# A two-mixture transformer kernel on one core: 384-column second-layer products, second-layer products moved behind the next expert's first products, sums moved ahead of splits

## The chip, the cores and the metric

The kernel runs on one core of one Trainium2 chip. Each of the core's engines works through its own list of instructions: TensorE (PE, with its weight loads shown apart as PEld), VectorE (DVE), ScalarE (ACT), GpSimd (POOL) and SyncE (SP, which issues the DMAs). They wait for one another on semaphores. The metric is the device time of one execution in microseconds (us), the median of several runs.

## The reference, cut to what matters

A tokenizer, an attention, a first mixture of experts, eight transformer layers and a second mixture follow one another over 2 x 288 = 576 tokens of width 192. The change touches the two mixtures:

```
# first mixture: 8 experts, hidden width 384, the two best of 8 count
logits = xf @ router_w.T;  probs = softmax(logits)
comb_w = probs * one_hot(top_k(probs, 2)).sum()
h = silu(xf @ gate_w[e].T) * (xf @ up_w[e].T)      # for each e
y = sum over e of (h * comb_w[:, e]) @ down_w[e].T  (+ residual)

# second mixture: 8 experts, hidden width 768, each expert's gates from one global top-k
scores = softmax(xf @ gate_weight.T).T              # 8 x 576
vals, idx = top_k(scores.reshape(-1), 2 * 576);  gate = those values, 0 elsewhere
h = gelu(xf @ w1[e] + b1[e])                        # for each e
y = sum over e of gate[e] * (h @ w2[e] + b2[e])
```

## The kernel before, in words

All experts are computed for all tokens. To keep precision at the matrix engine's fast rate, every operand is split in a high part (a copy rounded by ScalarE, "high") and a low part (value less high part, VectorE, "low"), and a product is made in passes: high x high, high x low, low x high. Weights are split in the same way, ScalarE for the high parts (lines 924, 921, 2056, 2059), VectorE for the low ones (lines 982 and 1902).

First mixture (mix_tensor, mix_scalar, mix_vector, from line 876). For each expert, PE makes six blocks of first-layer products (gate and up for three chunks of 128 hidden columns): each is 10 products of 288 columns (five_passes, line 856). Then come the second-layer products: six tiles of 96 tokens, nine products of 192 columns each (line 911), into two alternating PSUM banks. ScalarE applies silu (938), VectorE multiplies by up (997), ScalarE makes the high part (929), VectorE the low part (989), and VectorE adds each finished tile, times its routing weight, to H (1005). PE's second layer waits for the low parts of its own expert (`mid_lo`). There is one set of split weights, so VectorE splits the next expert's gate and up weights between the additions. The loops over experts are hardware loops.

Ahead of the mixture stands a norm: VectorE takes its statistics, GpSimd two small steps for the reciprocal deviation (176, 178), VectorE writes xn for six tiles (line 185), and PE turns each tile (845). Behind these two steps GpSimd's list goes on with memsets of tensors for the eight layers (layers_pool, lines 1582 to 1594), of which v_ext and qk_stack are the first; three carry a wait for the memset before. VectorE later adds m_in to H in one instruction (1029).

Second mixture (mix2_tensor, mix2_vector, from line 1920). For each expert: six blocks of ten first-layer products (856), then five token tiles (four of 128 rows, one of 64), each with six chunks of hidden columns and three products of 192 columns per chunk (line 1970). Two tiles share a PSUM bank. VectorE adds tiles to the sum H2s (2180), or ScalarE saves them for the first two experts, whose gates aren't known yet (2093, 2096). The gates come from a search in ten steps: VectorE counts (2170), PE totals the counts across partitions (total, 1977), VectorE settles a digit (2174). PE's totals stand in its list between the products. At the end VectorE adds the last expert's tiles and SyncE stores each as it is ready (1917).

Of the kernel before, what the change touches and what calls it, by code (L numbers as in the profile page):

```python
# [23 lines left out]
B = 2  # L24
D = 192
# [51 lines left out]
def build(nc, a, out):  # L77
# [8 lines left out]
    with ctx:  # L86
# [565 lines left out]
        ident_r = rb("ident_r", [TILE, TILE], F32R)  # L652
        pT = rb("pT", [128, 2, TOK])
        pT_parts = rb("pT_parts", [128, 2, 2, TOK], F32R)
        qk_w_parts = rb("qk_w_parts", [128, 2, 2, 2 * HALF], F32R)
        qk_parts = rb("qk_parts", [HALF, 2, 4, TOK], F32R)

        qk_stack = rb("qk_stack", [128, B, HEADS, 2, TOK], F32R)
        minus_max = rb("minus_max", [TILE, NT, HEADS], F32R)
        shift_rows = rb("shift_rows", [HEADS // 2, 2, TOK], F32R)  # L660
# [3 lines left out]
        oT = rb("oT", [128, 2, TOK])  # L664
        o_rec = rb("o_rec", [TILE, NT, 4])
        o_tmp = rb("o_tmp", [TILE, NT, 4, DH])

        layer_tensors.close()

# [205 lines left out]

        def mix_tensor(pe):
            turn_twice(pe, NORM_M + 1)
# [8 lines left out]
            with pe.Fori(0, E1) as e:  # L886
                pe.wait_ge(w_lo, 2 * e + 1)
                for m in range(F1C):
                    for up, signal in ((0, gate_done), (1, up_done)):
                        u = 2 * m + up  # L890
                        if u == 3 or u == 5:
                            pe.wait_ge(silu_done, e * F1C + (u - 3) // 2 + 1)
                        if u == 4:
                            pe.wait_ge(mid_ready, e * len(MIDS) + 1)
                        columns = slice(up * F1 + m * 128, up * F1 + (m + 1) * 128)
                        for b in range(B):
                            last = five_passes(bank[:, 2 * (u % 3) + b, 0:TOK], gate_up_parts, columns, b)
                        last.then_inc(signal, 1)
                pe.wait_ge(w_lo, 2 * e + 2)
                for i in range(TILES):  # L900
                    b, j = divmod(i, NT)
                    if i >= 2:
                        pe.wait_ge(m_added, e * TILES + i - 1)
                    tokens = slice(j * TILE, (j + 1) * TILE)
                    for c in range(F1C):
                        if j == 0 and c == (F1C - 1 if b == 0 else 0):
                            pe.wait_ge(mid_lo, e * len(MIDS) + F1C + b)
                        elif i == 0 and c == 0:
                            pe.wait_ge(mid_lo, e * len(MIDS) + F1C - 1)
                        for x, w in ((0, 0), (0, 1), (1, 0)):  # L910
                            last = nc.tensor.matmul(bank[0:TILE, 6 + i % 2, 0:D], hid_parts[:, x * F1C + c, b, tokens],  # L911
                                                    down_parts[:, w, c, :], start=(c == 0 and x + w == 0),
                                                    stop=(c == F1C - 1 and x == 1))
                    last.then_inc(down_done, 1)

        def mix_scalar(act):
            def weights_high(e, down):

                if down:
                    act.wait_ge(down_in, e * 16 + 16)  # L920
                    nc.scalar.activation(down_parts[:, 0, :, :], down_w[:, :, :], ACT.Copy).then_inc(w_hi, 1)
                else:
                    act.wait_ge(gate_up_in, e * 48 + 48)
                    nc.scalar.activation(gate_up_parts[:, 0, :, :], gate_up_w[:, :, :], ACT.Copy).then_inc(w_hi, 1)

            def high(e, k):
                m, b = MIDS[k]
                act.wait_ge(mid_ready, e * len(MIDS) + k + 1)
                nc.scalar.activation(hid_parts[:, m, b, :], siluT[:, m % 2, b, :], ACT.Copy).then_inc(mid_hi, 1)

            def run(e, last):
                for m in range(F1C):
                    if m >= 1:
                        high(e, m - 1)
                    act.wait_ge(gate_done, e * F1C + m + 1)
                    if m >= 2:
                        act.wait_ge(mid_lo, e * len(MIDS) + m - 1)
                    nc.scalar.activation(siluT[:, m % 2, :, :], bank[:, 2 * (2 * m % 3):2 * (2 * m % 3) + 2, 0:TOK],
                                         ACT.Silu).then_inc(silu_done, 1)
                for k in range(F1C - 1, len(MIDS)):  # L940
                    high(e, k)
                if not last:
                    act.wait_ge(up_done, e * F1C + F1C)
                    weights_high(e + 1, False)
                    act.wait_ge(down_done, e * TILES + TILES)
                    weights_high(e + 1, True)

            weights_high(0, False)
            weights_high(0, True)
            input_high(act, 1)  # L950
            act.wait_ge(exp8_in, 1)
            nc.scalar.activation(m_work[:, :, :], m_work[:, :, :], ACT.Exp).then_inc(exp8_done, 1)
            with act.Fori(0, E1 - 1) as e:
                run(e, False)
# [16 lines left out]
        def mix_vector(dve):  # L971
# [20 lines left out]
            def run(e, last):  # L992
                for k, (m, b) in enumerate(MIDS):
# [5 lines left out]
                    if m < F1C - 1:  # L999
                        low(e, k)  # L1000
# [1430 lines left out]
```

## Time and profile before

| | us |
|---|---|
| median of 3 runs (1196.39 to 1201.06) | 1197.83 |
| the profiled execution | 1197.37 |
| its span in the trace | 1195.7 |
| PE busy | 1047.1 (88%) |
| VectorE busy | 737.7 (62%) |
| ScalarE busy | 531.6 (44%) |
| GpSimd busy | 103.7 (9%) |

The span is what the profiler recorded from the first to the last instruction; 1.7 us of the execution lie around it. The first mixture lies between about 204 and 322.5 us of the span, the second between about 1031 and 1193. A busy share says how long an engine had instructions running, not whether they set the end; that is read from waits and from the chain.

### The profile page before, as it was taken

The page shows a single profiled execution, that of the slowest core. Times are in us where ns is not written, and L with a number is a line of the kernel's source. Part 1 is how long each engine was busy: PE and PEld are TensorE (multiplying, and loading weights), DVE is VectorE, ACT ScalarE, POOL GpSimd, SP SyncE. Part 2 cuts the span into 40 slices and gives each one's busy share as a digit, 9 for nine tenths or more (in the row PEclk, how much of TensorE's full clock was granted, in tenths as well). Part 3 has the DMA queues.
Part 4 walks back from the last instruction along what each step waited for, and adds up shares of the span by engine and source line. Part 5 has one row for each costly group of instructions (what it writes and reads, how often), then busy time and mean ns, then how long its engine had stood idle before and what let it go on. Part 6 is the DMA issues. An engine that isn't in the chain of part 4 may idle for free.

```text
span 1195.7 us, 20265 instructions
## 1 busy us (share of the span) xinstructions
PE 1047.1 (88%) x7257; PEld 815.0 (68%) x7257; DVE 737.7 (62%) x1760; ACT 531.6 (44%) x950; POOL 103.7 (9%) x146
## 2 busy tenths in 40 slices
PE   5888755999778999999899999989999997899998
PEld 2666524899645766667577666757666674799998
DVE  0765449666675666666656666666666664475663
ACT  0452111455215545544554554455455445555552
POOL 1001027000001010010101001010100101000000
PEclk9888755999958999999999999999999999899999
DMA  9200001222112103103112130131031030323200
GB/s 343 70 1 1 1 0 36 61 82 76 46 45 57 39 9 97 45 0 97 45 36 61 44 93 4 45 97 45 0 97 45 1 87 1 108 74 93 55 13 16
DMA packets 36937, 64.67 MB, mean 54 GB/s; under 512 B 7225, under 2 KB 22881, under 8 KB 36129
## 3 DMA queue, kind: packets, MB, share of 16 engines
q1 hardware_dynamic: 36896, 64.13, 19.0%
q8 instruction: 25, 0.41, 0.1%
q14 instruction: 16, 0.12, 0.0%
HBM read 41.78 MB, written 0.44 MB: 35 GB/s over the span
## 4 chain that ended last, share of the span: by engine, by line
PE 73%; DVE 14%; ACT 7%; issue 4%; DMA 1%; POOL 1%; ACTq 0%; SPq 0%; DVEq 0%; POOLq 0%
PE bank L687 11%; PE bank L856 9%; PE bank L1476 8%; PE bank L1427 8%; PE bank L1441 6%; PE bank L1970 6%; PE bank L1400 5%; PE bank L911 3%; ACT probs L1527 3%; PE bank L1377 2%; PE bank L1364 2%; DVE minus_max L1656 2%; PE bank L1448 2%; DVE xn L185 2%; PE bank L329 1%
## 5 line engine op out<-in xcount | busy, mean ns | idle before, releaser
L1656 DVE TENSOR_REDUCE minus_max<-bank 96x2 fp32r<-96x576 f32 x288 | 212.0, 750 | 71.3 <-PE bank L1400 69.1
L1527 ACT ACTIVATE probs<-bank 96x576 f32<-96x576 f32 x288 | 170.3, 641 | 59.6 <-PE bank L1427 57.0
L1400 PE MATMUL bank<-qk_stack 127*96 127x288 f32 x576 | 163.8, 371 | 9.3 <-DVE minus_max L1656 7.0
L1427 PE MATMUL bank<-qk_stack 128*96 128x288 f32 x576 | 122.3, 325 | 24.6 <-ACT probs L1527 23.3
L1427 PEld LDWEIGHTS bank<-qk_stack 128*96 128x96 f32 x576 | 75.2, 164 | 85.4 <-ACT probs L1527 77.1
L687 PE MATMUL bank<-xT,w 128*128 128x288 f32 x384 | 113.6, 421 | 6.8 <-ACT xT L1500 6.8
L1400 PEld LDWEIGHTS bank<-qk_stack 127*96 127x96 f32 x576 | 86.5, 169 | 47.7 <-DVE minus_max L1656 27.5
L1476 PE MATMUL bank<-w,hidT 128*96 128x192 f32 x576 | 110.1, 328 | 0.7 <-ACT hidT L1534 0.7
L1441 PE MATMUL bank<-probs,v_ext 128*32 128x288 f32 x1152 | 101.6, 426 | 1.8
L1476 PEld LDWEIGHTS bank<-w,hidT 128*96 128x96 f32 x576 | 89.2, 162 | 4.0 <-issue 2.8
L1534 ACT ACTIVATE hidT<-bank,m_cols 128x288 f32<-128x288 f32 x96 | 48.0, 500 | 83.7 <-PE bank L687 83.7
L687 PEld LDWEIGHTS bank<-xT,w 128*128 128x128 f32 x384 | 69.6, 196 | 22.8 <-issue 6.8
L856 PE MATMUL bank<-xA_parts,gate_up_parts 128*128 128x288 f32 x432 | 84.3, 305 | 0.4 <-DVE xB_parts L1889 0.4
L856 PEld LDWEIGHTS bank<-xA_parts,gate_up_parts 128*128 128x128 f32 x432 | 67.8, 196 | 0.7 <-DVE xB_parts L1889 0.5
L856 PE MATMUL bank<-xB_parts,gate_up_parts 128*128 128x288 f32 x288 | 63.3, 302 | 0.0
L1500 ACT ACTIVATE xT<-bank,m_cols 128x288 f32<-128x288 f32 (+1 forms) x32 | 17.1, 584 | 98.8 <-PE bank L1364 98.8
L1567 POOL TENSOR_TENSOR veps<-mv,eps 128x3 f32<-128x3 f32 x32 | 6.2, 195 | 592.6 <-DVE mv L1611 592.6
L2150 DVE TENSOR_TENSOR hid_low<-mid,hid_high 128x576 fp32r<-128x576 f32 (+1 forms) x61 | 37.1, 629 | 31.9 <-ACT hid_high L2065 31.5
L2085 ACT ACTIVATE mid<-bank,b_cols 128x576 f32<-128x576 f32 (+1 forms) x49 | 31.9, 665 | 47.2 <-PE bank L856 47.0
L911 PE MATMUL bank<-down_parts,hid_parts 128*96 128x192 f32 x432 | 44.3, 257 | 9.2 <-DVE hid_parts L989 8.6
L1520 ACT ACTIVATE shift_rows<-bank 6x288 fp32r<-6x288 f32 x32 | 12.5, 392 | 89.0 <-PE bank L1411 89.0
L911 PEld LDWEIGHTS bank<-down_parts,hid_parts 128*96 128x96 f32 x432 | 40.7, 162 | 12.1 <-DVE hid_parts L989 10.2
(307 smaller groups left out, 1854.1 us busy)
## 6 DMA issues: line engine op xcount, KB each, us to landing
qk_stack<-qk_parts SPq DMA_DIRECT2D x96, 216.0 KB, 3.6
w<-in_w SPq DMA_DIRECT2D x12, 576.0 KB, 6.0
w<-in_w_a SPq DMA_DIRECT2D x12, 384.0 KB, 4.8
patches<-in_patches SPq DMA_DIRECT2D x4, 1024.0 KB, 10.0
gate_up_w<-in_gate_up_a SPq DMA_DIRECT2D x8, 384.0 KB, 3.3
gate_up_w<-in_gate_up_b SPq DMA_DIRECT2D x16, 192.0 KB, 4.0
w<-in_w_b SPq DMA_DIRECT2D x16, 192.0 KB, 4.9
down_w<-in_down SPq DMA_DIRECT2D x8, 288.0 KB, 3.7
```

The lines of the kernel that those rows point to most:

```text
L687: last = nc.tensor.matmul(out_ap, lhs(c), rhs(c), start=(c == 0), stop=(c == 1))
L856: last = nc.tensor.matmul(out_ap, w, x, start=(k == 0), stop=(k == len(passes) - 1))
L911: last = nc.tensor.matmul(bank[0:TILE, 6 + i % 2, 0:D], hid_parts[:, x * F1C + c, b, tokens], down_parts[:, w, c, :], start=(c == 0 and x ...
L1400: last = nc.tensor.matmul(bank[0:TILE, 2 * (u % 2) + r, 0:TOK], qk_stack[0:SHIFT_ROW, b, 2 * g + r, 0, j * TILE:(j + 1) * TILE], qk_stack[ ...
L1427: last = nc.tensor.matmul(bank[0:TILE, 2 * (u % 2) + r, 0:TOK], qk_stack[:, b, 2 * g + r, 1, t * TILE:(t + 1) * TILE], qk_stack[:, b, 2 * ...
L1441: last = nc.tensor.matmul(bank[32 * r:32 * r + 32, 4 + quad % 2, 0:TOK], v_ext[:, b * NT + t, 4 * quad + r, :], probs[:, (2 * k + r // 2) ...
L1476: last = nc.tensor.matmul(bank[0:TILE, SIDE + j % 2, 0:D], hidT[:, c, j * TILE:(j + 1) * TILE], w2[:, c, :], start=(c == 0), stop=(c == ML ...
L1527: nc.scalar.activation(probs[0:TILE, u % 4, :, :], bank[0:TILE, 2 * (u % 2):2 * (u % 2) + 2, 0:TOK], ACT.Exp, scale=float(DH) ** -0.5).the ...
L1534: nc.scalar.activation(hidT[:, m, :], bank[:, SIDE + m % 2, 0:TOK], ACT.Gelu, bias=m_cols[:, M_B1 + m:M_B1 + m + 1]).then_inc(gelu_ready[b ...
L1656: nc.vector.tensor_reduce(minus_max[:, j, 2 * g:2 * g + 2], bank[0:TILE, 2 * (u % 2):2 * (u % 2) + 2, 0:TOK], AX.X, ALU.max, negate=True). ...
L1970: last = nc.tensor.matmul(bank[0:ROWS2[t], k, col:col + D], hid[:, t * 128:t * 128 + ROWS2[t]], parts[:, w, c, :], start=begins, stop=ends)
L2150: nc.vector.tensor_tensor(hid2_low[:, m, b, :], mid2[:, m, b, :], hid2_high[:, m, b, :].bitcast(F32), ALU.subtract).then_inc(hid2_lo, 1)
```

## The change

In the first mixture the loops over experts are written out. Two sets of split weights and of hidden parts alternate between experts, the second set in space that the layers use later (so ScalarE waits for the last second-layer product before it begins the layers). PE makes the first two blocks of expert e, then the second layer of expert e - 1, then the other four blocks of e. VectorE multiplies the first block of e, adds two tiles of e - 1, makes the low part of e's first block, and then adds the other four tiles with a quarter of the next weights' split behind each. ScalarE rounds the next expert's weights in the middle of an expert. The sum of H and m_in goes from VectorE to GpSimd, ahead of the memsets.

In the second mixture a chunk's high part is multiplied by the high and low weights side by side in one product of 384 columns, and its low part by the high weights in one of 192, which adds to the first half. Each tile now has a PSUM bank of its own (three in rotation); an addition takes 384 columns into a sum of two halves, and at the end VectorE adds the two halves, tile by tile, before the stores. The first two tiles of an expert do chunks 0 to 4 both before chunk 5 of either. VectorE adds tile 0 and tile 1 ahead of (quarters of) the weights' splits, and PE's totals stand at other places. GpSimd zeroes the second half of the sum.

```diff
@@ mix_tensor
-            with pe.Fori(0, E1) as e:
...
-                    for c in range(F1C):
-                        if j == 0 and c == (F1C - 1 if b == 0 else 0):
-                            pe.wait_ge(mid_lo, e * len(MIDS) + F1C + b)
...
+            for e in range(E1):
+                product(e, 0)
+                product(e, 1)
+                if e:
+                    down(e - 1)
+                for u in range(2, 2 * F1C):
+                    product(e, u)
+            down(E1 - 1)
@@ mix_pool
+            pool.wait_ge(normed, normed_base(NORM_M + 1))
+            nc.gpsimd.tensor_tensor(H[:, :, :], H[:, :, :], m_in[:, :, :], ALU.add).then_inc(x_attn, 1)
@@ mix_vector
-            step(nc.vector.tensor_tensor(H[:, :, :], H[:, :, :], m_in[:, :, :], ALU.add))
...
+            for e in range(1, E1):
+                mid(e, 0)
+                add(e - 1, 0)
+                add(e - 1, 1)
+                low(e, 0)
+                for i in range(2, TILES):
+                    add(e - 1, i)
+                    if e < E1 - 1:
+                        weights_low(e + 1, False, i - 2)
+                mid(e, 1)
+                low(e, 1)
...
@@ mix2_store
-                sp.wait_ge(y_added, adds_before(f"e{E2 - 1}") + t + 1)
...
+                sp.wait_ge(y_summed, t + 1)
@@ mix2_tensor
+                    if c < H2C - 1:
+                        nc.tensor.matmul(to, high, parts[:, :, c, :], start=(c == 0), stop=False)
+                        nc.tensor.matmul(to[:, 0:D], low, parts[:, 0, c, :], start=False, stop=False)
+                    else:
+                        nc.tensor.matmul(to[:, 0:D], low, parts[:, 0, c, :], start=False, stop=False)
+                        nc.tensor.matmul(to, high, parts[:, :, c, :], start=False, stop=True).then_inc(down_done, 1)
...
             for m in range(H2C):
                 up_first(1, m)
-                if m == 2:
-                    total(0)
-            total(1)
+            total(0)
             for t in range(T2):
                 down(0, t)
-                if t % 2 == 0:
-                    total(2 + t // 2)
+                if t >= 2:
+                    total(t - 1)
@@ mix2_pool
+            nc.gpsimd.memset(H2s[:, :, 1, :], 0.0).then_inc(h2_in, 16)
@@ mix2_vector
                 if e < E2 - 1:
                     weights_low(e + 1, True)
+                add_expert(e, 0)
                 if e < E2 - 2:
-                    weights_low(e + 2, False)
-                add_products(f"e{e}", e + 1, lambda t: s_gate[0:ROWS2[t], e, t:t + 1])
-            dve.wait_ge(y_added, T2 * len(ADDS))
+                    weights_low(e + 2, False, (0, 1))
+                add_expert(e, 1)
...
+            for t in range(T2):
+                dve.wait_ge(y_added, adds_before(f"e{E2 - 1}") + t + 1)
+                nc.vector.tensor_tensor(H2s[0:ROWS2[t], t, 0, :], H2s[0:ROWS2[t], t, 0, :], H2s[0:ROWS2[t], t, 1, :],
+                                        ALU.add).then_inc(y_summed, 1)
```

On PE, at the end of an expert's first-layer blocks in the first mixture, the list of the kernel before reads as follows (xB_parts and xA_parts are the tokens, hid_parts the hidden activations, mid_lo counts low parts made):

```order
L856 MATMUL bank<-xB_parts,gate_up_parts 128x288 x2
L899 REGISTER_ALU
L909 REGISTER_ALU [waits w_lo]
L911 MATMUL bank<-down_parts,hid_parts 96x192 [waits mid_lo]
L911 MATMUL bank<-down_parts,hid_parts 96x192 x5
```

At the same place, behind the first expert's blocks, the changed list has two blocks of the next expert (its weights are in gate_up_parts_b) and then the same second layer:

```order
L870 MATMUL bank<-xB_parts,gate_up_parts 128x288 x2
L870 MATMUL bank<-xA_parts,gate_up_parts_b 128x288 [waits mid_ready,w_lo]
L870 MATMUL bank<-xA_parts,gate_up_parts_b 128x288 x2
L870 MATMUL bank<-xB_parts,gate_up_parts_b 128x288 x2
L870 MATMUL bank<-xA_parts,gate_up_parts_b 128x288 x3
L870 MATMUL bank<-xB_parts,gate_up_parts_b 128x288 x2
L870 MATMUL bank<-xA_parts,gate_up_parts_b 128x288 [waits silu_done]
L870 MATMUL bank<-xA_parts,gate_up_parts_b 128x288 x2
L870 MATMUL bank<-xB_parts,gate_up_parts_b 128x288 x2
L870 MATMUL bank<-xA_parts,gate_up_parts_b 128x288 x3
L870 MATMUL bank<-xB_parts,gate_up_parts_b 128x288 x2
L938 MATMUL bank<-down_parts,hid_parts 96x192 [waits mid_lo,w_lo]
```

Twenty products stand between the last block and the second layer that waits for its low parts. On GpSimd, behind the two small steps of the norm ahead of the first mixture, the list before is:

```order
L178 TENSOR_TENSOR rstd<-veps,minus_half 128x6 [waits pool_step]
L1582 MEMSET v_ext 128x72x15
L1583 MEMSET v_ext 128x72
L1584 MEMSET qk_stack 128x24x288
L1586 MEMSET qk_stack 128x24x288 [waits presets]
```

and in the changed kernel:

```order
L178 TENSOR_TENSOR rstd<-veps,minus_half 128x6 [waits pool_step]
L1010 TENSOR_TENSOR H<-H,m_in 96x1152 [waits normed]
L1656 MEMSET v_ext 128x72x15
L1657 MEMSET v_ext 128x72
L1658 MEMSET qk_stack 128x24x288
L1660 MEMSET qk_stack 128x24x288 [waits presets]
```

One sum of 1152 columns has come between the norm's step and the memsets. At the end of VectorE's list, behind the last expert's low parts, the kernel before has the five additions (H2s is the sum, bank the PSUM banks):

```order
L2180 SCALAR_TENSOR_TENSOR H2s<-bank,s_gate,H2s 128x192 [waits down2_done,y_added]
L2180 SCALAR_TENSOR_TENSOR H2s<-bank,s_gate,H2s 128x192
L2180 SCALAR_TENSOR_TENSOR H2s<-bank,s_gate,H2s 128x192 [waits down2_done]
L2180 SCALAR_TENSOR_TENSOR H2s<-bank,s_gate,H2s 128x192
L2180 SCALAR_TENSOR_TENSOR H2s<-bank,s_gate,H2s 64x192 [waits down2_done]
```

and the changed kernel:

```order
L2276 SCALAR_TENSOR_TENSOR H2s<-bank,s_gate,H2s 128x384 [waits down_done,y_added]
L2276 SCALAR_TENSOR_TENSOR H2s<-bank,s_gate,H2s 128x384 [waits down_done] x3
L2276 SCALAR_TENSOR_TENSOR H2s<-bank,s_gate,H2s 64x384 [waits down_done]
L2396 TENSOR_TENSOR H2s<-H2s 128x192 [waits y_added] x4
L2396 TENSOR_TENSOR H2s<-H2s 64x192 [waits y_added]
```

The additions are twice as wide, and the five sums stand behind the last of them.

## Rows read from the trace of the kernel before

**Rows 1.** The page's first and fourth parts: busy times, and the chain that ended last.

```profile
PE 1047.1 (88%) x7257; PEld 815.0 (68%) x7257; DVE 737.7 (62%) x1760; ACT 531.6 (44%) x950; POOL 103.7 (9%) x146
...
PE 73%; DVE 14%; ACT 7%; issue 4%; DMA 1%; POOL 1%; ACTq 0%; SPq 0%; DVEq 0%; POOLq 0%
```

**Rows 2.** Busy us by stretch: its length, PE, PEld, DVE, ACT, POOL; then granted clock.

```profile
175.90:197.10 21.20, 3.83 (x20) 2.95 (x21) 21.16 (x7) 0.00 (x0) 21.03 (x10) 0.50 0.00 1
221.10:308.10 87.00, 80.27 (x687) 78.14 (x686) 57.72 (x114) 43.53 (x60) 0.00 (x0) 1.00 0.25 75
1102.00:1174.60 72.60, 71.89 (x600) 70.54 (x599) 44.46 (x90) 36.26 (x55) 0.00 (x0) 1.00 0.10 28
```

**Rows 3.** The timeline at the norm ahead of the first mixture (start, us, engine, operation).

```profile
174.59 1.32 POOL L178 TENSOR_TENSOR rstd<-veps,minus_half 128x6 f32<-128x6 f32 x1
...
175.86 1.00 POOL L1582 MEMSET v_ext<- 128x1080 f32 x1
175.94 6.93 DVE L185 TENSOR_SCALAR xn<-m_in,mv,rstd 96x192 f32<-96x192 f32 x1 [1.72 <-POOL rstd L178]
...
176.88 5.88 POOL L1584 MEMSET qk_stack<- 128x6912 f32 x1
...
182.80 5.99 DVE L185 TENSOR_SCALAR xn<-m_in,mv,rstd 96x192 f32<-96x192 f32 x1
```

**Rows 4.** Line 185 by tile: duration in ns, least/median/most, then first and last start.

```profile
L185 DVE TENSOR_SCALAR m_in<-H,mv,rstd x6: 370/372/375, 169.6 to 171.1; 96x192 f32<-96x192 f32 x6
```

**Rows 5.** GpSimd's largest sum of two tiles, from its groups (mean ns of one).

```profile
L1576 POOL TENSOR_TENSOR R<-R,m_row 96x576 f32<-96x576 f32 x16 | 22.6, 1410 | 17.7 <-DVE xn L1617 17.7
```

**Rows 6.** The timeline of PE where one expert of the first mixture passes to the next.

```profile
286.86 0.43 PE L856 MATMUL bank<-xB_parts,gate_up_parts 128*128 128x288 f32 x2
287.13 0.71 PE L911 MATMUL bank<-down_parts,hid_parts 128*96 128x192 f32 x6
288.88 4.93 PE L911 MATMUL bank<-down_parts,hid_parts 128*96 128x192 f32 x48 [1.04 <-DVE hid_parts L989]
293.65 0.57 PE L856 MATMUL bank<-xA_parts,gate_up_parts 128*128 128x288 f32 x3
```

**Rows 7.** Whom PE waited for in the first mixture: us in total, times, longest.

```profile
PE bank L911 <- DVE hid_parts L989: 8.6, 9, 1.0
```

**Rows 8.** The timeline of PE at the last expert of the first mixture.

```profile
317.88 4.55 PE L911 MATMUL bank<-down_parts,hid_parts 128*96 128x192 f32 x48 [1.03 <-DVE hid_parts L989]
```

**Rows 9.** The timeline of PE in the second layer of the last expert.

```profile
1184.17 0.27 PE L1970 MATMUL bank<-down_parts,hid_low 128*128 128x192 f32 x1
...
1184.62 0.47 PE L1970 MATMUL bank<-down_parts,hid_high 128*128 128x192 f32 x2 [0.18 <-DVE hid_low L2150]
...
1185.03 0.39 PE L1970 MATMUL bank<-down_parts,hid_high 128*128 128x192 f32 x2
...
1188.05 0.38 PE L1970 MATMUL bank<-down_parts,hid_high 128*128 128x192 f32 x2
```

**Rows 10.** The chain in order of time, last mixture (start, us, engine, tile, line, count).

```profile
1156.79 6.67 PE bank L856 x50
```

**Rows 11.** Whom PE waited for in the second mixture.

```profile
PE bank L1977 <- DVE s_count L2170: 3.7, 3, 1.7
PE bank L1970 <- DVE hid_low L2150: 1.3, 6, 0.4
```

**Rows 12.** The timeline of PE in the attention ahead: plain fp32 products of 384 columns.

```profile
134.81 7.98 PE L687 MATMUL bank<-a_w,xT 128*96 128x384 f32 x24
```

**Rows 13.** VectorE's last addition, and a sum of 192 columns earlier.

```profile
1030.75 0.35 DVE L1681 TENSOR_TENSOR R<-R,bank 96x192 f32<-96x192 f32 x1 [0.82 <-PE bank L1476]
...
1192.86 0.41 DVE L2180 SCALAR_TENSOR_TENSOR H2s<-bank,s_gate,H2s 64x192 f32<-64x192 f32 x1 [0.85 <-PE bank L1970]
```

**Rows 14.** Stores of the result by SyncE, durations in ns.

```profile
L1917 SPq DMA_DIRECT2D out<-H2s x5: 332/432/554, 1187.8 to 1193.3; - x5
...
DMA to landing us min/median/max: 1.6/1.7/1.9
```

More of the change, by code:

```diff
@@ L928, in high, with gate @@
                 act.wait_ge(mid_ready, e * len(MIDS) + k + 1)
[L929 to L946, printed above, removed]
+                nc.scalar.activation(hid_of(e)[:, m, b, :], silu_of(e, m)[:, b, :], ACT.Copy).then_inc(mid_hi, 1)
+            def gate(e, m):
+                act.wait_ge(gate_done, e * F1C + m + 1)
+                u = 2 * m
+                if e * F1C + m >= 2:
+                    act.wait_ge(mid_lo, mids_by(e, m - 2) if m >= 2 else mids_by(e - 1, m + 1))
+                nc.scalar.activation(silu_of(e, m), bank[:, 2 * (u % 3):2 * (u % 3) + 2, 0:TOK], ACT.Silu).then_inc(silu_done, 1)
             weights_high(0, False)
             weights_high(0, True)
+            nc.scalar.activation(table_carrier[:, :], eps5[0:1, 0:1], ACT.Exp)
             input_high(act, 1)
@@ L952, in mix_scalar @@
             nc.scalar.activation(m_work[:, :, :], m_work[:, :, :], ACT.Exp).then_inc(exp8_done, 1)
-            with act.Fori(0, E1 - 1) as e:
-                run(e, False)
-            run(E1 - 1, True)
+            for e in range(E1):
+                gate(e, 0)
+                if e == 0:
+                    weights_high(1, False)
+                high(e, 0)
+                if 0 < e < E1 - 1:
+                    weights_high(e + 1, False)
+                gate(e, 1)
+                high(e, 1)
+                if e < E1 - 1:
+                    if e:
+                        act.wait_ge(down_done, e * TILES)
+                    weights_high(e + 1, True)
+                gate(e, 2)
+                high(e, 2)
+                high(e, 3)
         def mix_pool(pool):
@@ L2046, in mix2_tensor @@
                     up(e, m)
-                    if e == 3 and m == 3:
-                        bias_products()
+                    if e == 3 and m == 1:
+                        bias_products(range(3))
+                    if e == 3 and m == 4:
+                        bias_products(range(3, T2))
                 for t in range(T2):
@@ L2118, in mix2_scalar @@
                 if e < EARLY:
-                    save(e, 2)
-                    save(e, 4)
+                    for t in range(1, T2):
+                        save(e, t)
                 if e == EARLY:
```

338 lines of the change are left out of this document (206 added, 132 removed).

## The prediction

> **What bounds the kernel now.** I read the page first. PE is busy 1047.1 of 1195.7 us and carries 73% of the chain that ended last [rows 1], so a microsecond counts where PE waits, or where its products take longer than they must. Then the stretches that the change touches. The reader is to see three different places in them. In front of the first mixture, from 175.9 to 197.1, PE is busy 3.83 of 21.20 us at a granted clock of 0.50 (the 1.2 GHz level) while VectorE and GpSimd both show 21 [rows 2]. In six experts of the first mixture PE is busy 80.27 of 87.00 us at clock 1.00 (2.4 GHz), VectorE 57.72. In four experts of the second PE is busy 71.89 of 72.60: there only cheaper products help.
>
> Then the waits. In the first mixture PE waits 8.6 us in nine waits for VectorE's low parts [rows 7]. In the second it waits 3.7 us in three waits for the search's counts and 1.3 us in six for low parts [rows 11].
>
> **The first mixture's order.** Behind the last block of an expert, PE makes six products that need only older low parts, then stands 1.04 us until the chain multiply, round, subtract has run for the last chunk [rows 6]. The change puts twenty products between them. Sixty of a later block run in 6.67 us per 50 [rows 10], 133 ns each, so twenty take 2.7 us, more than what PE now waits for: the wait goes for experts 0 to 6. The last expert keeps it, since nothing follows. What is late next is VectorE: PE may begin tile i only when tile i - 2 has been added. VectorE makes a low part between additions 1 and 2 and a split behind each later one, so I leave PE some of such waiting. The sum: an expert's 54 second-layer products take from 287.13 to 293.65 now [rows 6], 6.52 us. At the pace of the last expert, which has no splits in between, 48 in 4.55 us, or 94.8 ns [rows 8], they take 5.12. I add 0.45 for waits for additions (the bounds are nothing, and 1.4, the whole difference) and get 0.95 us per expert, for experts 1 to 6: 5.7 us. Expert 0 I cost at nothing: its gap goes too, but VectorE now splits four quarters of the next weights before its second multiply, and those wait for a DMA and for ScalarE. Bounds: its own wait of about 1 us saved, or as much lost.
>
> The second set of buffers costs no time on an engine. ScalarE's new wait at the start of the layers is covered by the norm in front of them. Unrolled lists are what the second mixture already has, and there PE is busy 99% [rows 2].
>
> **GpSimd's new sum.** This is the part that speaks against the change. Line 185 takes 372 ns for a tile of this size when GpSimd is still [rows 4]. In front of the first mixture the first of the six takes 6.93 us and ends as the first qk_stack memset does, 176.88 + 5.88; the second takes 5.99 and ends with the second [rows 3]. So VectorE stood behind whatever GpSimd ran, and PE behind VectorE. The change puts a sum of 96 x 1152 ahead of these memsets. A sum of 96 x 576 takes 1.41 us [rows 5]; twice that is 2.8, or 2.7 if part of it is fixed. The row says that the first tile was let in neither behind the v_ext memset (175.86 + 1.00) nor behind the small one that follows it, but behind all three, so I take the whole sum as delay: 2.7 us later. Bounds: 0.3 (it is let in behind the sum, and only the memsets' hand-over counts) and 3.2. VectorE's own sum, which goes, was off PE's path (VectorE's low parts and splits for the first block stood before it).
>
> The Trainium skill (SBUF — State Buffer, "Who interferes with whom") says that VectorE's two-port instructions and GpSimd's exclude each other: who issues first holds the shared pair for one whole instruction. The trace agrees in kind, 5.99 us instead of 0.37 [rows 3, 4]. By that rule the first tile would have slipped in at 176.86, and it did not; by the rule the delay would be the 0.3 us, which is in the second case below.
>
> **Products of the second mixture.** Nine chunk-tiles run from 1185.03 to 1188.05 [rows 9], 335.6 ns for three products of 192 columns, 111.9 each. In the change a chunk-tile is one product of 384 and one of 192. The trace has two rates for split operands: 94.8 ns for 192 columns behind a 96-column weight load [rows 8] and 133.4 ns for 288 columns behind a 128-column one [rows 10]. They lie 0.40 ns per column apart, so 384 columns take 133.4 + 40 = 173.4. The 192-column product keeps the 111.9: while it runs, the next 128 weight columns must be loaded, as now. Together 285.3, 50.3 less. Four full tiles with six chunks are 24 per expert, 1.21 us, times eight: 9.7 us. The 64-row tile I cost at nothing. Bounds: the short product takes 94.8 (12.9 us in all), or the wide one takes what the trace shows for 384 columns of plain fp32, 24 in 7.98 us, 332 ns each [rows 12], which is the slower rival. I take the first, since both of its rates come from split operands.
>
> The Trainium skill (TensorE: Matmul & The Clock Gate, "LDWEIGHTS" and "Back-to-back issue gap") gives columns/1.2 ns for a weight load and columns/2.4 + 2.5 ns for a product. Estimated from it, the pair takes 162.5 + 106.7 = 269 ns and the change saves 12.7 us here. The trace has 133.4 ns where it would have 122.5 [rows 10], so the rows' pace stands.
>
> **Order in the second mixture.** Chunk 5 of the first tile now comes after five chunks of the second. In the row, PE starts a product at 1184.17 and the next at 1184.62, where 0.11 is usual: 0.34 us lost [rows 9], in six experts [rows 11], 2.0 us; five chunk-tiles of 0.285 cover it. The totals move: total 0 behind the last block, the others later. Of the 3.7 us in three waits the first two (before expert 0's second layer) go, but totals 2, 3 and 7 come to stand closer behind VectorE's counts. I take 1.6 us saved; bounds 3.7 saved and 1.5 lost. Additions of 384 columns cost VectorE 0.17 us more each (0.41 for 192 [rows 13]; I scale by half), 0.9 per expert; it is busy 44.46 of 72.60 us, so that is covered, and a bank is needed again only three tiles later. GpSimd's memset falls beside three xn tiles for which PE has first-layer blocks to do: nothing.
>
> **The tail.** Now VectorE's last addition takes 0.41 us, one store follows and lands 1.7 us later [rows 13, 14]. In the change the addition takes 0.58, then five sums of 0.35 (0.28 apart) follow, and five stores are issued one after another at 0.43 each [rows 13, 14], four of which were gone by now. The last store leaves SyncE 2.2 us later than now. Nothing hides this.
>
> **Sum.** 1197.4 (profiled execution, 0.5 below the median) - 5.7 + 2.7 - 9.7 - 2.0 - 1.6 + 2.2 = 1183.3. I say 1183.5.
>
> **Rivals.**
> 1. Both open prices fall low: GpSimd delays by 0.3 instead of 2.7, and the short product runs at 94.8 ns, 3.2 us more saved. 1177.8. For it: three later xn tiles did slip in behind single memsets. Against it: the first didn't, and a 128-column load has never been shorter than 111.9 in a chain.
> 2. VectorE becomes the bound in the first mixture: low part and splits between additions hold PE as long as the gap did, and the 5.7 us are not saved. 1189.1. For it: 0.45 us of waiting is my guess, and each addition waits for the split before it. Against it: VectorE is busy 57.72 of 87.00 us [rows 2].
> 3. Slower: the wide product, whose weights lie in two pieces, streams at the plain fp32 rate, 332 ns. Eight experts have 240 of them: 240 x 159 ns is 38.2 us more, 1221.7. It decides from 232 ns per product on (13.9 us of gain / 240 above 173.4). Against it: 288 columns take 133.4.
> That PE waits as much for a bank as it did for low parts is a weaker form of the second.
>
> **How the numbers follow.** The forecast has 0.62, the first rival 0.18, the second 0.15, the third 0.05. About 0.5% (6 us) is what a measurement can tell from no change; the line is 1191.8. The forecast, the first and most of the second lie below it: faster 0.91, same 0.05, slower 0.04. The range reaches from a little under the first rival to a little over the second, 1176 to 1190; the expert 0, total and addition bounds of about 2 us each fit in it, the third rival doesn't.
>
> **What would show it.** Right: no wait of the second layer for low parts but in the last expert of the first mixture, and an expert there in about 13.5 us; the six xn tiles in about 24 us instead of 21; pairs of wide and short products at 0.285 us and an expert of the second mixture near 16.5; five sums and five stores behind the last product. Wrong: xn as fast as before or faster, PE waiting for additions in either mixture for more than half a microsecond per expert, or wide products far from 173 ns.

## The result and the profile after

| | kernel before | changed kernel |
|---|---|---|
| median, us (4 runs each) | 1197.12 | 1177.13 |
| lowest to highest | 1196.39 to 1201.06 | 1175.77 to 1178.28 |
| profiled execution, us | 1197.37 | 1178.28 |
| its span | 1195.7 | 1176.6 |

The ratio is 0.983 (95% interval 0.980 to 0.985): 20 us faster. Forecast were 1183.5 and a range of 1176 to 1190, so the time lies inside, near the lower end. The first and fourth parts of the page of the changed kernel, which answer to [rows 1]:

```profile
PE 1036.3 (88%) x7017; PEld 803.5 (68%) x7017; DVE 745.5 (63%) x1764; ACT 525.7 (45%) x949; POOL 107.3 (9%) x148
...
PE 73%; DVE 13%; ACT 6%; issue 5%; DMA 1%; POOL 1%; ACTq 0%; SPq 0%; DVEq 0%; POOLq 0%
```

The shares look as before; the page alone doesn't show where 20 us went. The same three stretches as in [rows 2] do (six experts of the first mixture, and three of the second instead of four):

```profile
176.30:199.97 23.67, 3.74 (x20) 2.87 (x21) 23.64 (x7) 0.00 (x0) 23.50 (x10) 0.50 0.00 1
225.70:303.50 77.80, 77.80 (x687) 77.42 (x686) 54.11 (x112) 33.82 (x53) 0.00 (x0) 1.00 0.27 81
1105.10:1154.70 49.60, 49.60 (x361) 48.49 (x361) 37.72 (x66) 26.91 (x41) 0.00 (x0) 1.00 0.09 28
```

PE now has no idle time in the mixtures' steady part: 77.80 busy of 77.80 us, and 49.60 of 49.60. Six experts of the first mixture take 77.8 instead of 87.0. The stretch ahead of it became longer. Its timeline, against [rows 3]:

```profile
174.97 1.32 POOL L178 TENSOR_TENSOR rstd<-veps,minus_half 128x6 f32<-128x6 f32 x1
176.26 2.60 POOL L1010 TENSOR_TENSOR H<-H,m_in 96x1152 f32<-96x1152 f32 x1
...
176.33 23.71 DVE L185 TENSOR_SCALAR xn<-m_in,mv,rstd 96x192 f32<-96x192 f32 x6 [1.72 <-POOL rstd L178]
...
179.84 5.88 POOL L1658 MEMSET qk_stack<- 128x6912 f32 x1
```

GpSimd's sum took 2.60 us and the six tiles 23.71 instead of 21.14. PE where one expert passes to the next, and at the last one, against [rows 6] and [rows 8]:

```profile
246.72 5.14 PE L938 MATMUL bank<-down_parts,hid_parts 128*96 128x192 f32 x54
251.70 0.58 PE L870 MATMUL bank<-xA_parts,gate_up_parts_b 128*128 128x288 f32 x3
...
310.56 4.54 PE L938 MATMUL bank<-down_parts_b,hid_parts_b 128*96 128x192 f32 x48 [1.04 <-DVE hid_parts_b L1051]
```

The 54 products follow one another without a wait, 4.98 us from the first to the next block; only the last expert keeps its gap. Whom PE waited for, against [rows 7] and [rows 11]:

```profile
PE bank L938 <- DVE hid_parts_b L1051: 1.0, 1, 1.0
...
PE bank L2079 <- DVE s_count L2266: 0.4, 1, 0.4
```

8.6 us in nine waits have become 1.0 in one, and the 3.7 us for the counts 0.4. The wide and the short product of the second mixture, in the last expert, against [rows 9]:

```profile
1164.22 0.36 PE L2071 MATMUL bank<-down_parts,hid_high 128*128 128x384 f32 x1
1164.42 0.25 PE L2072 MATMUL bank<-down_parts,hid_low 128*128 128x192 f32 x1
1164.50 0.36 PE L2071 MATMUL bank<-down_parts,hid_high 128*128 128x384 f32 x1
...
1165.36 0.36 PE L2071 MATMUL bank<-down_parts,hid_high 128*128 128x384 f32 x1
```

Four chunks take 1.14 us, 0.285 each, as forecast. The starts of the weight loads of the same products:

```profile
1164.24 0.19 PEld L2072 LDWEIGHTS bank<-down_parts,hid_low 128*128 128x128 f32 x1
1164.42 0.19 PEld L2071 LDWEIGHTS bank<-down_parts,hid_high 128*128 128x128 f32 x1
1164.53 0.19 PEld L2072 LDWEIGHTS bank<-down_parts,hid_low 128*128 128x128 f32 x1
```

And the tail, the last product, the last addition, the sums and the stores, against [rows 13] and [rows 14]:

```profile
1171.09 0.34 PE L2075 MATMUL bank<-down_parts,hid_high 128*64 128x384 f32 x1
...
1171.46 0.61 DVE L2276 SCALAR_TENSOR_TENSOR H2s<-bank,s_gate,H2s 64x384 f32<-64x384 f32 x1 [0.97 <-PE bank L2075]
1172.00 1.42 DVE L2396 TENSOR_TENSOR H2s<-H2s 128x192 f32<-128x192 f32 x5
...
1172.37 2.39 SPq L2011 DMA_DIRECT2D out<-H2s  x5
```

**The span, stage by stage.** Each difference is that of two starts in the timelines of PE, VectorE or the span's end.

| from ... to | before | changed | difference |
|---|---|---|---|
| start to the first xn tile | 175.94 | 176.33 | +0.4 |
| to the first mixture's first product | 27.96 | 30.52 | +2.6 |
| to its last expert's 48 products | 113.98 | 103.71 | -10.3 |
| to the layers' first product | 13.99 | 13.99 | 0.0 |
| to the gate logits (eight layers) | 698.68 | 700.29 | +1.6 |
| to the last product | 162.02 | 146.25 | -15.8 |
| to the end | 3.13 | 5.51 | +2.4 |
| span | 1195.7 | 1176.6 | -19.1 |

The +0.4 and +1.6 are in code that the change doesn't touch. Over the runs below the eight layers took 693.7 to 702.5 us with the same instructions, so single profiles of this kernel differ by some microseconds that mean nothing; the stages are what is compared.

### The profile page after: what moved, and what is told of

It is laid out like the page before. It is cut to its first block, busy times and chain, and to the rows that moved or that the text cites. A ratio compares the mean times of both kernels' runs of the same rounds, so it can differ in the third digit from the quotient of the medians.

```text
span 1176.6 us, 19475 instructions
## 1 busy us (share of the span) xinstructions
PE 1036.3 (88%) x7017; PEld 803.5 (68%) x7017; DVE 745.5 (63%) x1764; ACT 525.7 (45%) x949; POOL 107.3 (9%) x148
## 4 chain that ended last, share of the span: by engine, by line
PE 73%; DVE 13%; ACT 6%; issue 5%; DMA 1%; POOL 1%; ACTq 0%; SPq 0%; DVEq 0%; POOLq 0%
PE bank L701 11%; PE bank L870 9%; PE bank L1549 8%; PE bank L1500 8%; PE bank L1514 6%; PE bank L1473 5%; PE bank L938 3%; PE bank L2071 3%; ACT probs L1600 3%; PE bank L1450 2%; PE bank L1437 2%; DVE xn L185 2%; PE bank L1521 2%; DVE minus_max L1730 2%; PE bank L329 1%
## 5 line engine op out<-in xcount | busy, mean ns | idle before, releaser
L870 PE MATMUL bank<-xA_parts,gate_up_parts 128*128 128x288 f32 x288 | 57.2, 309 | 0.4 <-DVE xB_parts L1983 0.4
L1717 DVE SCALAR_TENSOR_TENSOR qk_parts<-bank,p_cols,qk_parts 96x288 fp32r<-96x288 f32 x64 | 30.2, 509 | 27.5 <-ACT qk_parts L1588 27.5
L870 PEld LDWEIGHTS bank<-xA_parts,gate_up_parts 128*128 128x128 f32 x288 | 46.3, 200 | 0.5 <-DVE xB_parts L1983 0.5
L1691 DVE TENSOR_SCALAR xn<-R,mv,rstd 96x192 f32<-96x192 f32 x96 | 30.6, 373 | 21.2 <-POOL rstd L1643 21.2
L1514 PEld LDWEIGHTS bank<-probs,v_ext 128*32 128x32 f32 x1152 | 22.9, 108 | 30.9 <-issue 13.4
## 6 DMA issues: line engine op xcount, KB each, us to landing
patches<-in_patches SPq DMA_DIRECT2D x4, 1024.0 KB, 10.3
```

The costliest lines, as they stand in the source:

```text
L870: last = nc.tensor.matmul(out_ap, w, x, start=(k == 0), stop=(k == len(passes) - 1))
L1514: last = nc.tensor.matmul(bank[32 * r:32 * r + 32, 4 + quad % 2, 0:TOK], v_ext[:, b * NT + t, 4 * quad + r, :], probs[:, (2 * k + r // 2) ...
```

## The experiments

All nine start from the changed kernel; the text calls them run 1 to 9. Ratios are to the kernel before, run beside them (1196.9 to 1198.0 us); that of the changed kernel is 0.983.

**1. GpSimd's work behind VectorE's xn.**

```diff
-            pool.wait_ge(normed, normed_base(NORM_M + 1))
+            pool.wait_ge(normed, normed_base(NORM_M + 2))
             nc.gpsimd.tensor_tensor(H[:, :, :], H[:, :, :], m_in[:, :, :], ALU.add).then_inc(x_attn, 1)
```

> The edit: GpSimd waits until VectorE has written all six xn tiles of the norm ahead of the first mixture, and only then makes its sum of H and m_in and its memsets. Theory (VectorE stands behind whatever GpSimd runs): the six tiles, 23.71 us in the changed kernel, fall to about 1.8 to 2.3 us, the mixture starts about 21.5 us earlier and nothing of it is given back, since the memsets (25 us) and the sum (2.6) now lie beside blocks in which VectorE makes products and differences that were not held in the trace: about 1155.6 us. Rival (the memsets hold VectorE wherever they stand): VectorE's first multiplies and low parts of the mixture are held instead, 5.9 us at a time, and less than 10 us is saved: 1167 or more.

Measured: 1155.99 us, ratio 0.966 (0.964 to 0.968). The timeline of VectorE, PE and GpSimd there:

```profile
174.32 1.82 DVE L185 TENSOR_SCALAR xn<-m_in,mv,rstd 96x192 f32<-96x192 f32 x6 [1.72 <-POOL rstd L178]
...
174.75 5.44 PE L859 MATMUL bank<-ident,xn 96*128 96x96 f32 x36 [11.08 <-DVE xn L185]
176.22 2.62 POOL L1010 TENSOR_TENSOR H<-H,m_in 96x1152 f32<-96x1152 f32 x1 [1.94 <-DVE xn L185]
```

Six tiles in 1.82 us, 21.9 less, and the time fell by 21.1. The mixture's first product comes 10.42 us behind the first tile instead of 30.52, 20.1 less; it isn't 21.9 because the tiles now come faster than PE turns them, so that its 36 products end 4.1 us behind the last tile instead of 2.3. The memsets now lie beside the mixture's first expert, and no loss shows there: up to the last expert's 48 products the mixture takes 104.26 us, and 103.71 to 104.55 in the changed kernel and the other runs that leave its order alone. So VectorE's 21 us were waiting for GpSimd alone, and this wait, which the kernel before has as well, is larger than all that the change gained. The rival falls.

**2. The sum behind the memsets.** GpSimd's sum with its wait is put behind the last memset.

> The edit: GpSimd's sum of H and m_in stands behind the memsets instead of ahead of them. Theory (the whole sum is delay for VectorE's xn, the 2.7 us of the prediction): xn's six tiles take 21.1 us again instead of 23.7 and the time falls by 2.6 to about 1174.5. Rival (the sum costs the path nothing, the later start of the mixture comes from elsewhere): xn stays near 23.7 or the mixture starts no earlier, 1177.

Measured: 1175.28 us, ratio 0.982 (0.980 to 0.985); by the times it can't be told from the changed kernel. The timelines of VectorE, GpSimd and PE:

```profile
174.40 21.14 DVE L185 TENSOR_SCALAR xn<-m_in,mv,rstd 96x192 f32<-96x192 f32 x6 [1.72 <-POOL rstd L178]
...
199.54 2.65 POOL L1668 TENSOR_TENSOR H<-H,m_in 96x1152 f32<-96x1152 f32 x1
199.75 2.76 DVE L887 TENSOR_TENSOR xB_parts<-xT,xB_parts 64x288 fp32r<-64x288 f32 x1
...
204.65 1.06 PE L870 MATMUL bank<-xA_parts,gate_up_parts 128*128 128x288 f32 x3 [2.14 <-DVE gate_up_parts L1034]
```

The six tiles take 21.14 us, the length of before: ahead of the memsets the sum lengthens them by 2.57 us, its own duration. That part of the theory holds. But the mixture's first product comes 30.25 us behind the first tile, hardly sooner than the 30.52 of the changed kernel, so the rival's second condition is met too. Behind the memsets the sum runs beside VectorE's low part of xB, which takes 2.76 us instead of the 0.46 it took in the changed kernel, and PE stands 2.14 us for the low parts of the weights that follow. So the sum costs the path some 2.3 us at this place too, and moving it here gains next to nothing. In run 1 it lies beside a scaling out of PSUM and holds nothing.

**3. A pause between sum and memsets.**

```diff
             nc.gpsimd.tensor_tensor(H[:, :, :], H[:, :, :], m_in[:, :, :], ALU.add).then_inc(x_attn, 1)
+            pool.wait_ge(x_attn, TILES + 1)
```

> The edit: GpSimd waits for its own sum before it begins the memsets; nothing is moved. Theory (VectorE is let in where GpSimd's list stops for a wait, one tile at each): the first xn tile ends near 179 instead of 185.8, the second with the first qk_stack memset, and the last tile one memset earlier, by 0.5 to 1 us: about 1176.5. Rival 1 (VectorE gets in only behind the large memsets): the first tile still ends near 185.8 and the time is the same, 1177.1. Rival 2 (once in, VectorE keeps the turn as long as it has tiles): all six follow the sum, xn is done near 181 and the time falls by some 18 us to 1159.

Measured: 1174.69 us (1168.24 to 1177.65), ratio 0.982 (0.980 to 0.983), no difference that times show. From the timelines of VectorE (in three pieces) and GpSimd:

```profile
174.06 2.65 DVE L185 TENSOR_SCALAR xn<-m_in,mv,rstd 96x192 f32<-96x192 f32 x1 [1.71 <-POOL rstd L178]
...
176.64 7.16 DVE L185 TENSOR_SCALAR xn<-m_in,mv,rstd 96x192 f32<-96x192 f32 x2
...
176.66 1.00 POOL L1657 MEMSET v_ext<- 128x1080 f32 x1
```

The first tile is now let in right behind the sum, after 2.65 us; in the changed kernel the first tile needed 9.50 and ended with the first qk_stack memset, the longest of the six in the row of its line:

```profile
L185 DVE TENSOR_SCALAR xn<-m_in,mv,rstd x6: 708/3591/9499, 176.3 to 198.8; 96x192 f32<-96x192 f32 x6
```

So a wait in GpSimd's list lets VectorE in, and it gets one tile and not all six (rival 2 falls, as rival 1). But the second tile came in behind v_ext, where no wait stands, so a wait isn't needed; why the first tile of the changed kernel passes three instruction ends and the second here only one, these runs don't show. The six took 22.20 us, 1.5 less; the theory's place was right, its size low.

**4. Sums of halves tile by tile.** In the last expert the sum of tiles 0 to 2 follows the addition of tile 2, and those of tiles 3 and 4 their own additions.

> The edit: VectorE adds the two halves of a tile as soon as that tile's last addition is made, instead of all five behind the last addition. Theory (the five sums and the five stores behind the last product are 2.2 us that nothing hides): four sums and four stores fall beside PE's products again, from the last product to the end 3.4 us instead of 5.5, time 1175.0. Rival (the end is set by the landing of the stores or by the waits of VectorE for its own additions, and not by the number of stores): within 0.5 us of 1177.1.

Measured: 1175.20 us, ratio 0.981 (0.980 to 0.982). The tail in the timelines of PE, VectorE and SyncE:

```profile
1167.40 0.34 PE L2075 MATMUL bank<-down_parts,hid_high 128*64 128x384 f32 x1
...
1167.78 0.61 DVE L2276 SCALAR_TENSOR_TENSOR H2s<-bank,s_gate,H2s 64x384 f32<-64x384 f32 x1 [0.58 <-PE bank L2075]
1168.42 0.35 DVE L2287 TENSOR_TENSOR H2s<-H2s 64x192 f32<-64x192 f32 x1
...
1165.39 3.97 SPq L2011 DMA_DIRECT2D out<-H2s  x5
```

From the last product to the end (1171.2) it is 3.80 us instead of 5.51: 1.71 saved where 2.1 were expected. What is left above the 3.13 of before is the wider addition and one sum. The rival falls.

**5. The second layer behind its own blocks again.**

```diff
                 product(e, 1)
-                if e:
-                    down(e - 1)
                 for u in range(2, 2 * F1C):
                     product(e, u)
-            down(E1 - 1)
+                down(e)
```

with VectorE's and ScalarE's lists put into the matching order.

> The edit, in the first mixture alone: PE makes the second layer of an expert right behind that expert's own blocks again; VectorE's additions alternate with the splits as in the kernel before, ScalarE rounds the next gate and up weights ahead of the expert's first silu. The loops stay written out and both sets of buffers stay. Theory (the order gives the whole gain of 1.51 us per expert): PE waits 1.04 us for low parts in seven more experts and 0.2 to 0.4 more for additions, an expert takes 14.2 to 14.5 us instead of 12.98, the time rises by 8 to 10 to 1185 to 1187 us. Rival (written-out loops and a second set of buffers give a third or more of it by themselves): an expert takes 13.9 or less, below 1183.5.

Measured: 1188.77 us, ratio 0.994 (0.992 to 0.996). PE in one expert:

```profile
263.46 0.70 PE L938 MATMUL bank<-down_parts_b,hid_parts_b 128*96 128x192 f32 x6
265.38 4.83 PE L938 MATMUL bank<-down_parts_b,hid_parts_b 128*96 128x192 f32 x48 [1.22 <-DVE hid_parts_b L1050]
...
278.04 0.69 PE L938 MATMUL bank<-down_parts,hid_parts 128*96 128x192 f32 x6
```

An expert takes 14.58 us, the 14.5 of before, with the gap back at 1.22. Written-out loops and the second set of buffers give nothing by themselves; they only allow the order. It costs 11.6 us, above the 8 to 10 expected: the gap is 1.22 and not 1.04, and expert 0 waits 3.2 in three places.

**6. Splits ahead of the sums.**

```diff
-                add(e - 1, 0)
-                add(e - 1, 1)
-                low(e, 0)
-                for i in range(2, TILES):
-                    add(e - 1, i)
-                    if e < E1 - 1:
-                        weights_low(e + 1, False, i - 2)
+                for i in range(TILES):
+                    if i < 4 and e < E1 - 1:
+                        weights_low(e + 1, False, i)
+                    add(e - 1, i)
+                    if i == 1:
+                        low(e, 0)
```

> The edit, in the first mixture alone: VectorE makes a quarter of the next weights' split ahead of each of the first four additions of an expert, instead of behind the third to sixth; PE's order stays as changed. Theory (PE waits for nothing in the second layer only because the additions stand ahead of the splits; with two banks each late addition is felt, and the first split waits for ScalarE): PE waits for additions 1.5 to 3 us per expert in six experts, 9 to 18 us slower than the changed kernel, 1186 to 1195. Rival (VectorE has 29 of 87 us to spare, its order matters little): within 2 us of 1177.1.

Measured: 1200.81 us, ratio 1.003 (1.001 to 1.005): the whole gain of the change is gone. The timelines of PE and VectorE in one expert:

```profile
254.94 1.78 PE L938 MATMUL bank<-down_parts,hid_parts 128*96 128x192 f32 x18
259.03 5.10 PE L938 MATMUL bank<-down_parts,hid_parts 128*96 128x192 f32 x36 [2.31 <-DVE H L1056]
...
258.09 0.56 DVE L1036 TENSOR_TENSOR gate_up_parts<-gate_up_w,gate_up_parts 128x384 fp32r<-128x384 f32 x1 [2.12 <-ACT gate_up_parts L969]
258.57 0.41 DVE L1056 SCALAR_TENSOR_TENSOR H<-bank,m_prob,H 96x192 f32<-96x192 f32 x1
...
263.08 0.41 DVE L1056 SCALAR_TENSOR_TENSOR H<-bank,m_prob,H 96x192 f32<-96x192 f32 x1 [1.05 <-PE bank L938]
```

VectorE stands 2.12 us for ScalarE's rounding with a finished tile's addition queued behind; PE has both banks full and stands 2.31. The other 36 products then take 4.9 us to the next block instead of some 3.3, and not because of the additions: PE has no further wait, and by 263.08 it is VectorE that waits for PE. The clock of this stretch, by busy times and granted clock, tells why:

```profile
259.03:264.00 4.97, 4.97 (x37) 4.83 (x38) 3.41 (x8) 0.00 (x0) 0.00 (x0) 0.66 0.20 62
```

Behind PE's wait the granted clock falls to 0.50 for a while. A mean of 0.66 over 4.97 us is 3.4 us at half speed, 1.7 us lost. (In the kernel before, with waits of 1.04, it stays at 1.00 [rows 2].) An expert takes 17.0 us, 4.0 more, 24 over six. More than the 9 to 18 expected: the wait of 2.31 lies in the 1.5 to 3 of the theory, and the clock behind it wasn't priced. VectorE has the same instructions as in the changed kernel, in another order.

**7. Totals and counts as before.** PE's totals and VectorE's counts and digits in the order of the kernel before (total 0 behind the third block, total 1 ahead of the second layer, each later total at an earlier place).

> The edit, in the second mixture alone: PE's totals and VectorE's counts and digits stand at the places of the kernel before; products, banks and sums stay as changed. Theory 1 (the trace of the changed kernel: 3.3 us less waiting for counts): PE waits 3.3 to 4.2 us more, 1180.4 to 1181.3, with waits of about 1.7 and 0.9 before expert 0's second layer and 1.0 in expert 1. Theory 2 (the prediction's term, 1.6: other waits take the place of half of it): 1178.7.

Measured: 1184.22 us, ratio 0.990 (0.988 to 0.992), 7.1 above the changed kernel, and 7.07 is what the second mixture is longer: both numbers were low. Waits for counts are 3.1 us in three, only 2.7 more, and one of 0.6 for a low part is new. Expert 0's rest of the first layer and its second layer, by busy times and granted clock, in this kernel:

```profile
1032.50:1042.61 10.11, 8.02 (x35) 7.32 (x35) 8.15 (x30) 6.08 (x14) 0.00 (x0) 0.55 0.28 78
1042.61:1053.82 11.21, 11.21 (x67) 10.98 (x68) 8.18 (x23) 4.38 (x7) 0.00 (x0) 0.80 0.17 54
```

and in the changed one:

```profile
1034.18:1039.95 5.77, 5.76 (x33) 5.76 (x33) 5.39 (x21) 4.18 (x10) 0.00 (x0) 0.70 0.00 0
1039.95:1049.85 9.90, 9.45 (x69) 8.83 (x68) 8.86 (x26) 6.45 (x13) 0.00 (x0) 1.00 0.43 141
```

and the rest of the first layer in the kernel before:

```profile
1039.90:1049.78 9.88, 7.21 (x35) 6.63 (x35) 7.98 (x30) 6.24 (x15) 0.00 (x0) 0.65 0.27 80
```

In run 7 and in the changed kernel the clock falls to 1.2 GHz (0.50) soon after PE's waits of 0.6 and 0.4 us for the last turned tokens. In the changed kernel PE goes on without a gap and the clock is back at 1.00 when the second layer begins; here PE stands 1.5 and 0.5 us for counts and the clock comes back only in the second layer. At 0.50, a mean of 0.55 over 10.11 us is 9.1 us, one of 0.80 over 11.21 is 4.5: 13.6 us at half speed, against 3.5 (0.70 over 5.77). Of the 10.1 us more, the waits fill 2; the other 8 cost half their length, which is the other 4 us. But the order alone doesn't set this price: the kernel before, with longer waits for the same counts (1.75 and 0.92 us), is at half speed for 6.9 us there. Why it was 13.6 here, these runs don't show.

**8. Two products of 192 for the wide one,** in the middle four of six chunks.

```diff
-                    if c < H2C - 1:
+                    if 0 < c < H2C - 1:
+                        nc.tensor.matmul(to[:, 0:D], high, parts[:, 0, c, :], start=False, stop=False)
+                        nc.tensor.matmul(to[:, D:2 * D], high, parts[:, 1, c, :], start=False, stop=False)
+                        nc.tensor.matmul(to[:, 0:D], low, parts[:, 0, c, :], start=False, stop=False)
+                    elif c == 0:
```

> The edit, in the second mixture's second layer: for the middle four of six chunks the product of 384 columns is made as two of 192 with the same hidden part loaded for each; banks, order and additions stay as changed. Theory (the time is in the number of products with a 128-column load): 335.6 ns a chunk instead of 285.5 in 128 chunk-tiles of 128 rows, nothing in the 32 of 64 rows, 6.4 us slower, 1183.5. Rival (the gain per chunk comes from the order of the chunks or from a bank for each tile, not from the wide product): a chunk stays near 286 ns, within 2 us of 1177.1.

Measured: 1182.60 us, ratio 0.987 (0.986 to 0.989), 5.5 above; the second mixture is 5.28 us longer. PE in the last expert:

```profile
1171.10 0.27 PE L2071 MATMUL bank<-down_parts,hid_high 128*128 128x192 f32 x1
1171.21 0.28 PE L2072 MATMUL bank<-down_parts,hid_high 128*128 128x192 f32 x1
...
1171.43 0.27 PE L2071 MATMUL bank<-down_parts,hid_high 128*128 128x192 f32 x1
```

Three starts are 0.33 us apart as before. The gain per chunk is the wide product, as the theory had it, though 5.3 us and not 6.4, and why less wasn't looked into; the second layer itself is longer by 0.66 us in the later experts (9.24 against 8.58), eight of which make the 5.28.

**9. Edits 1 and 4 together.**

> Both edits at once: GpSimd's sum and memsets behind the six xn tiles of the first mixture's norm, and VectorE's sums of halves tile by tile at the end. Theory (the two places have nothing to do with each other): 21.1 us and 1.7 us saved add up, 1177.1 - 22.8 = 1154.3; xn takes 1.8 us, the last product is followed by 3.8 us. Rival (the stages between give part of it back): above 1157.

Measured: 1155.30 us (1153.97 to 1158.79), ratio 0.965 (0.963 to 0.968): 21.8 us under the changed kernel, 42.6 under the one before. xn's row:

```profile
L185 DVE TENSOR_SCALAR xn<-m_in,mv,rstd x6: 369/370/375, 173.9 to 175.4; 96x192 f32<-96x192 f32 x6
```

and from the last product (1147.41) to the end (1151.2) it is 3.8 us. The two edits add up within what the layers vary by. This is the lowest median of all, though by the times it can't be told from run 1.

## Why the prediction was right or wrong

The time lies in the range, 6.4 us under the forecast: 4.6 us came from the first mixture's order and 2.6 from the totals beyond their terms, and the rest is within what single executions differ by.

- **First mixture's order: right in kind, mis-sized.** The term was 0.95 us for each of experts 1 to 6, and nothing for expert 0. Measured were 1.51 each (14.49 to 12.98) and 1.02 for expert 0 (17.26 to 16.24, the twenty products of expert 1 taken off): 10.3 in the stage instead of 5.7. Two sizes were wrong. The pace of 94.8 ns was a row's duration over its count [rows 8], and such a duration holds the end of the last product; from start to start 54 products take 4.98 us, 92.2 ns, as the row "5.14 x54" with the next start shows, 0.14 us less. And the 0.45 us left for additions didn't come at all, since the additions stand ahead of the splits. Run 6 shows how much that order is worth: 4 us per expert, 2.3 of waiting and 1.7 of the clock. Run 5 shows that order is all of it.
- **Expert 0** was costed at nothing for fear of VectorE's four splits of the next weights. The gap went, and nothing of its size came in its place. The 1.02 us are those of the changed kernel's profile; in runs 1 to 4 and 7 to 9, with the same code there, expert 0 has waits of 0.2 to 0.7 us and takes 0.4 to 0.8 us longer, so the saving is rather 0.2 to 0.6.
- **GpSimd's sum: right,** 2.56 us from the first tile to the first product (27.96 to 30.52) where 2.7 was the term. The choice to take the whole sum as delay held: in run 2 the tiles are shorter by 2.57. The working had no term for what the sum would cost elsewhere; run 2 has it, some 2.3 us. The memset of the second sum's half lengthens three xn tiles of the second mixture, 1.51 us for 0.95, and PE's next products are no later: nothing, as forecast. The Trainium skill (SBUF — State Buffer, "Who interferes with whom") would let the first tile in behind one whole instruction; it passed three ends and needed 9.50 us, while the second tile of run 3 came in behind a single memset. In kind the rule holds, as a count of instructions it doesn't here.
- **Products of 384 and 192: right for the pair,** 285 ns where 285.3 was forecast, 9.6 us over 192 chunk-tiles. Neither bound came true: the pair took neither 268 nor 444. How it divides isn't settled: the weight loads start 0.18 and 0.11 us apart, near the 173.4 and 111.9 of the working, but the products themselves start 0.20 and 0.09 apart. The working has a slip: by its rows 96 more columns cost 38.6 ns (133.4 less 94.8) and not 40, which gives 283.9 for the pair. Run 8 shows the wide product by itself, at 5.3 us for 128 of the chunk-tiles.
- **Chunk 5's order: right as far as the trace shows;** the 0.34 us stall is gone from the waits. No run undid it alone.
- **Totals: mis-sized.** 1.6 us was chosen between the 3.7 that PE waited and a loss of 1.5, for fear of new waits. Of 15.8 us that the second mixture lost, 9.6 are products and 2.0 the stall of chunk 5, which leaves 4.2; 3.3 of them are waits for counts. The other 0.9 is about what the clock gives, by the stretches in run 7: half speed lasts 6.9 us before, 1.75 of them a wait, and 3.5 in the changed kernel, 0.8 us. The working had no term for what the clock does around a wait; in run 7 that is the larger part, in run 6 two fifths.
- **The tail: right,** +2.38 for +2.2 (run 4).
- **The rivals.** The time is that of rival 1 (1177.8), but neither of its two reasons came true: the sum did delay by its whole length, the short product did not become shorter. Its number was met by other terms. Rival 2 needs VectorE's other order (run 6) to come true; rival 3 had no sign in the trace.

## What to carry to other kernels

Where two engines hold each other up, what stands beside what matters more than how much each has to do: before a critical VectorE step, look at what GpSimd has queued, let it wait until the step is done, and look again at what it then runs beside (run 2). With two banks, put the additions that free them ahead of anything that waits for a third engine. When a pace is taken from grouped rows, go from start to start, and when a wait of PE goes, price the clock behind it too.

## What the hardware showed that was not expected

- Three runs with identical layer code took 693.7 (run 3), 700.3 (the changed kernel) and 702.5 us (run 8) in the layers. The layers in the changed kernel and in run 3, by busy times and granted clock:

```profile
324.55:1024.84 700.29, 641.13 (x4419) 461.52 (x4419) 442.09 (x1048) 343.62 (x625) 56.20 (x80) 0.96 0.18 49
```

```profile
321.09:1014.82 693.73, 634.63 (x4418) 457.14 (x4419) 442.09 (x1048) 342.75 (x625) 56.08 (x80) 0.97 0.18 49
```

  Of the 6.6 us between the two, 6.5 are PE's busy time, VectorE's is the same to 0.01, and the mean granted clock is 0.96 in the one and 0.97 in the other. So PE's products themselves took longer. (Of run 8's further 2.2 us PE's busy time, 641.6, has only 0.4.) That the clock makes the whole difference is likely but was not shown.
- The same 25 us of memsets held VectorE for 21 us where it scales tiles from SBUF, and cost it nothing where it makes products and differences of two tensors or scales out of PSUM (run 1). The Trainium skill (SBUF — State Buffer, "Who interferes with whom") has an instruction with two inputs from SBUF held by GpSimd's reads and not by an instruction that only writes; run 1 agrees, with nothing lost beside the memsets, and so does run 2, in which the sum, which reads two tensors, held such a difference for 2.76 us instead of 0.46.
- A wait of PE of 2.31 us, between stretches in which it was busy all the time, was followed by products at 1.2 GHz in each expert that had it (run 6); the clock cost 1.7 us on top of the wait.
